# Attention and int4 feed-forward block: value products in blocks, whole-number feed-forward weights, another order of VectorE's work

## What was changed

- Value products: instead of one step's products in each step, the four steps of a query tile are multiplied in one block (in steps 6 and 2). The turned probabilities get 4 buffers instead of 2. The values lie in 4 slots in rotation, and ScalarE's copy of the previous tile's values goes.
- Feed-forward: a @ b is no longer made. The quantised weights are kept as whole numbers times a power of two in one f16 half; per tile there are 8 products instead of 12, and one for the low-rank part. The low-rank part is made per group in 16 small products (y @ a, in halves), one ScalarE and one VectorE operation.
- The order of several pieces over the steps changes on TensorE, ScalarE and VectorE: the remote projection from step 2 to 0, the latent queries from step 6 to 4, the gates to the end of step 3, and on VectorE the statistics, normalisation, gating and the feed-forward's end.
- In the drain, the last two groups' feed-forward goes to the two score banks.

```diff
 # TensorE
-                        mm = pe.matmul(ps_loc[HD * h:HD * h + HD, c * P:c * P + P], vals[:, p, j + side, f:f + HD],
-                                       prob_t[:, s % 2, side, h, :], start=(side == 0), stop=(side == 1))
+                        mm = pe.matmul(ps_loc[HD * h:HD * h + HD, c * P:c * P + P],
+                                       vals[:, v_slot(p, j + side - 1), f:f + HD],
...
-                    mm = three(ring_bank(g, "ffn", j)[:], lambda s, k: yT[:, s, k, j * P:j * P + P],
-                               lambda s, k: wffn[:, s, k, :], KC)
+            def low_rank(g):
...
+                    for n in range(KC // 2):
+                        for part in range(2):
+                            for half in range(2):
+                                for pair in range(2):
+                                    k, at = 2 * pair + n, HD * (2 * half + pair)
+                                    block = 4 * part + 2 * half
+                                    mm = pe.matmul(ring_bank(g, "lr")[at:at + HD, 0:GTOK],
+                                                   lr_a[:, k, block:block + 2, :].rearrange("p s r -> p (s r)"),
+                                                   yT[:, part, k, :], start=(n == 0 and part == 0),
+                                                   stop=(n == 1 and part == 1))
+            def ffn_whole(g, j):
...
+                    for k in range(KC):
+                        for part in range(2):
+                            pe.matmul(ffn_bank(g, j)[:], yT[:, part, k, j * P:j * P + P], wffn[:, k, :],
+                                      start=(k == 0 and part == 0), stop=False)
+            def ffn_low(g, j):
...
+                    after(pe, lr_out, g - 1)
+                    ring_done(pe.matmul(ffn_bank(g, j)[:], lr_s[:, j * P:j * P + P], lr_b[:], start=False,
+                                        stop=True), "ffn")
                 between = [
-                    lambda: (turn_x(g, 0), turn_x(g, 1), pool_rows(g), values(g, 0)),
+                    lambda: (turn_x(g, 0), turn_x(g, 1), pool_rows(g), values(g, 0), remote(g, 0), remote(g, 1)),
                     lambda: (latent_scores(g), latent_v_turn(g), qk(g, 0), latent_kv(g)),
-                    lambda: (remote(g, 0), remote(g, 1), qk(g, 1)),
-                    lambda: (qk(g, 2), gates(g, 0), gates(g, 1)),
-                    lambda: (qk(g, 3), gate_rows(g, 0), gate_rows(g, 1)),
+                    lambda: qk(g, 1),
+                    lambda: qk(g, 2),
+                    lambda: (qk(g, 3), rq(g), gate_rows(g, 0), gate_rows(g, 1)),
                     lambda: (values(g, 1), ffn(g, 0), latent_turn(g)),
-                    lambda: (rq(g), ffn(g, 1), latent_out(g)),
+                    lambda: ffn(g, 1),
                     lambda: (project(g, 0), project(g, 1)),
                 ]
...
-                    turn_a()
-                    a_times_b(0), a_times_b(1)
-                    pe.wait_ge(ab_copied, 1)
-                    a_times_b(2), a_times_b(3)
...
-                    for act_on, back in ((turn, 2), (attend, 3)):
-                        at = steps_of(g, p, s, back)
-                        if is_group(at[0]):
-                            act_on(*at)
+                    if s == 2 and is_group(g - 1):
+                        for c in range(NC):
+                            attend(g - 1, 1 - p, NC + c)
+                    if s == 6:
+                        for c in range(NC):
+                            attend(g, p, c)
+                        latent_out(g)
+                    at = steps_of(g, p, s, 2)
+                    if is_group(at[0]):
+                        turn(*at)
+                    if s == 3:
+                        gates(g, 0), gates(g, 1), low_rank(g)
 # TensorE, the drain
-                ffn(g + 1, 0), project(g + 1, 0), turn_y(g + 1, 1), project(g + 1, 1), ffn(g + 1, 1), turn_y(g + 2, 0)
-                turn_y(g + 2, 1), ffn(g + 2, 0), ffn(g + 2, 1)
+                ffn_whole(g + 1, 0), project(g + 1, 0), turn_y(g + 1, 1), low_rank(g + 1), project(g + 1, 1)
+                ffn_low(g + 1, 0), ffn(g + 1, 1), turn_y(g + 2, 0), ffn_whole(g + 2, 0), turn_y(g + 2, 1)
+                low_rank(g + 2), ffn_whole(g + 2, 1), ffn_low(g + 2, 0), ffn_low(g + 2, 1)
 # ScalarE
-            def copy_ab(k):
...
-            def carry(g):
...
-            def scale_ab():
...
-            def ffn_high(n):
...
+            def low_rank_high(g):
...
+                    act.activation(lr_s[:], ring_bank(g, "lr")[:, 0:GTOK], ACT.Copy, scale=lr_scale[:]).then_inc(lr_hi, 1)
 # GpSimd
-                        (1, 0): [lambda: low_half_on_pool(pool, "ffn", 0)],
-                        (1, 1): [lambda: low_half_on_pool(pool, "ffn", 1)]}
 # VectorE
-            def quantise_add():
+            def quantise_take():
                 for n, w in enumerate(w_ffn):
-                    dve.wait_ge(ab_scaled, n + 1)
-                    dve.scalar_tensor_tensor(w, w, ROUND, ab[n], ALU.subtract, ALU.add).then_inc(w_ffn_done, 1)
+                    dve.tensor_scalar(wffn[:, n * HALF:n * HALF + HALF], w, ROUND, col(up, FFN), ALU.subtract,
+                                      ALU.mult).then_inc(ffn_ready, 1)
+            def low_rank_low(g):
...
+                    dve.scalar_tensor_tensor(lr_s[upper], ring_bank(g, "lr")[upper, 0:GTOK], 1.0 / INNER, lr_s[upper],
+                                             ALU.mult, ALU.subtract).then_inc(lr_out, 1)
-                        lambda: (qk_high(g, 0), latent_kv(g)),
-                        lambda: (qk_high(g, 1), stats_x(g)),
-                        lambda: (qk_high(g, 2), gated(g, 0), gated(g, 1), latent_invert(g)),
-                        lambda: (qk_high(g, 3), values(g, 1), norm_x(g)),
-                        lambda: None,
-                        lambda: (latent_parts(g), finish(g, 1), residual(g, 0), stats_y(g - 1, 0), residual(g, 1))]
+                        lambda: (qk_high(g, 0), latent_kv(g), stats_x(g)),
+                        lambda: qk_high(g, 1),
+                        lambda: (low_rank_low(g), gate_parts(g, 0), gate_parts(g, 1), qk_high(g, 2), latent_invert(g)),
+                        lambda: (qk_high(g, 3), values(g, 1), norm_x(g, 0)),
+                        lambda: (norm_x(g, 1), finish(g, 0)),
+                        lambda: (latent_parts(g), residual(g, 0), stats_y(g - 1, 0), residual(g, 1))]
...
             prepared = {(0, 0): [lambda: take_tops(2)], (0, 3): [third_scales], (0, 5): [quantise_clip],
-                        (0, 7): [gate_weights, quantise_round, quantise_add]}
+                        (0, 7): [gate_weights, quantise_round], (1, 0): [quantise_take], (1, 1): [low_rank_weights]}
```

More of the change, by code:

```diff
@@ L70 @@
     ("v", 0, 0), ("vt", 0, 0), ("v", 1, 0), ("rem", 0, -1), ("rem", 1, -1), ("ls", 0, 0), ("yt", 0, -2),
[L71 to L74, removed]
+    ("gate", 0, -1), ("gate", 1, -1), ("yt", 1, -2), ("rep", 0, -1), ("rep", 1, -1), ("lr", 0, -2), ("ffn", 0, -2),
+    ("ffn", 1, -2), ("lt", 0, 0), ("lo", 0, 0), ("out", 0, -1), ("out", 1, -1), ("rem", 0, 0), ("rem", 1, 0),
+    ("gate", 0, 0), ("rep", 0, 0), ("gate", 1, 0), ("yt", 0, -1), ("rep", 1, 0), ("out", 0, 0), ("yt", 1, -1),
+    ("lr", 0, -1), ("out", 1, 0), ("yt", 0, 0), ("yt", 1, 0), ("lr", 0, 0)]
+TURNED = 4
+V_TILES = 4
 X_BY_PE = 2
@@ L114, in preln_block @@
         wout = sb("wout", [P, 2, KC, D], F16)
-        wffn = sb("wffn", [P, 2, KC, D], F16)
+        wffn = sb("wffn", [P, KC, D], F16)
+        lr_a = sb("lr_a", [P, KC, 8, RANK], F16)
+        lr_b = sb("lr_b", [P, D], F16)
+        lr_scale = sb("lr_scale", [P, 1], F32)
+        lr_pick = sb("lr_pick", [P, 1], F32)
+        lr_s = sb("lr_s", [P, GTOK], F16)
         gate_l = sb("gate_l", [P, HD], F32)
@@ L221, in preln_block @@
[L221 to L228, removed]
+        ones = spare(0)
+        zeros = spare(1).rearrange("p (j l) -> p j l", j=GT_TILES)
+        tiny = spare(2).rearrange("p (c h f) -> p c h f", c=NC, h=HQ)
@@ new lines, in preln_block, with narrow @@
+        a_rows = spare(4).rearrange("p (k r) -> p k r", k=KC)
+        b_rows, low_rows, same_head, gcol, halves, in_half = (spare(n) for n in range(5, 11))
+        before_gates = gate_h[:].bitcast(F32)
+        def narrow(first, n):
+            return before_gates[:, first:first + n]
+        bound, pow2, inv2, rem_top, qk_max, ffn_max, out_sum, topcol, tops = (
+            narrow(first, n) for first, n in ((0, 11), (11, 11), (22, 11), (33, 1), (34, KC), (38, 2), (40, 2), (42, 1),
+                                              (43, 13)))
@@ L230, in bank @@
+        amax, diag = gate[:, 0:P], gate[:, P:2 * P]
+        up = sb("up", [P, 11], F32)
+        down = sb("down", [P, 11], F32)
+        int4 = sb("int4", [P, 4], F32)
+        int4_step, int4_inv, ab_top, b_scale = (int4[:, n:n + 1] for n in range(4))
         def bank(name):
@@ L264, in preln_block @@
                   "rout": [(wrout, w_rout, ROUT)],
```

(145 more changed lines are left out.)

179 lines of the change are left out of this document (76 added, 103 removed), and 4 rows, old and new, of the table RING.

## What the kernel has to compute

```
def reference(x, ...):                       # per core x: 2048 x 512, f32
    xn = layernorm(x)
    q, k, v = split(xn @ qkv_w + qkv_b)      # 16 heads of 32
    local  = softmax over the last 128 keys (q k^T / sqrt(32)) @ v
    pooled = mean of xn over 32-token chunks # 64 latent tokens
    rk, rv = split(pooled @ rkv_w + rkv_b);  rq = xn @ rq_w + rq_b
    remote = softmax over earlier chunks (rq rk^T / sqrt(32)) @ rv @ rout_w + rout_b
    g = sigmoid(local @ gl_w + remote @ gr_w)             # per head and token
    x = x + (g * local + (1 - g) * remote) @ out_w + out_b
    y = layernorm(x)
    step = max|W| / 7;  Wq = clip(round(W / step), -8, 7) * step     # W: 512 x 512
    return x + y @ Wq + bias + (y @ a) @ b                # a: 512 x 16, b: 16 x 512
```

## The kernel as it stood

| what | value |
| --- | --- |
| median of 3 runs | 451.2 us (450.95 to 453.01) |
| the profiled execution's own time | 451.32 us |
| its span (slowest core, core 1) | 449.6 us |
| spans of the 8 cores | 443.4 to 449.6 us |
| TensorE busy | 399.8 us, 89% of the span |
| VectorE busy | 370.4 us, 82% |
| ScalarE busy | 318.3 us, 71% |
| GpSimd busy | 289.3 us, 64% |
| chain of waits, by engine | TensorE 72%, ScalarE 14%, VectorE 8% |
| TensorE busy in 0 to 50 us | 24.37 us |
| TensorE busy in 400 to 425 and 425 to 450 us | 21.74 and 18.42 us |

### Its profile

One profiled execution on the slowest core, in us unless ns is written; L12 is line 12 of the kernel. 1 busy time (PEld: TensorE's weight loads), 2 busy tenths in 40 slices (PEclk: granted clock), 3 DMA queues, 4 the chain that ended last, 5 costly groups with the idle time before them and its releaser, 6 DMA issues.

```text
span 449.6 us, 11633 instructions; the slowest of 8 cores (443.4 to 449.6 us)
## 1 busy us (share of the span) xinstructions
PE 399.8 (89%) x4234; PEld 274.5 (61%) x4234; DVE 370.4 (82%) x739; ACT 318.3 (71%) x992; POOL 289.3 (64%) x283
## 2 busy tenths in 40 slices
PE   0475989588989999999999999999999999799785
PEld 0363577357855886578657865786578655655432
DVE  5888659978797989898989888988897969979552
ACT  1544759988995698569856985698658975997411
POOL 4983104746775777578757875778566746846872
PEclk9997689888998999999999999999999999989799
DMA  7984301351025322762155124522343232000301
GB/s 201 288 224 121 95 2 45 85 118 39 25 66 105 115 56 63 137 125 48 48 138 146 43 54 120 156 43 63 96 118 48 72 95 72 1 2 2 93 26 70
DMA packets 45897, 38.95 MB, mean 87 GB/s; under 512 B 29888, under 2 KB 30912, under 8 KB 45840
## 3 DMA queue, kind: packets, MB, share of 16 engines
q1 hardware_dynamic: 43872, 38.03, 33.1%
q0 software_dynamic: 416, 0.17, 0.3%
q10 hardware_dynamic: 1552, 0.01, 0.2%
HBM read 15.64 MB, written 4.19 MB: 44 GB/s over the span
## 4 chain that ended last, share of the span: by engine, by line
PE 72%; ACT 14%; DVE 8%; issue 3%; DMA 2%; POOL 1%; SPq 0%; DVEq 0%; ACTq 0%
PE wide L548 46%; PE ps_loc L594 7%; PE ps_pt L579 6%; ACT prob L900 5%; PE ps_prev L562 4%; PE ps_own L570 2%; PE wide L751 2%; DMA stage<-L_attn_qkv_w 2%; ACT qk_f L928 1%; ACT prob L891 1%; DVE qk_max L1300 1%; PE wide L698 1%; PE wide L761 1%; DVE prob L1465 1%; PE wide L675 1%
## 5 line engine op out<-in xcount | busy, mean ns | idle before, releaser
L900 ACT ACTIVATE prob<-prob,ebias,scales 128x128 f32<-128x128 f32 x256 | 123.2, 482 | 2.1
L1224 POOL TENSOR_TENSOR prob<-prob,pinv 128x512 f32<-128x512 f32 x64 | 66.8, 1043 | 83.2 <-DVE pinv L1474 76.8
L548 PE MATMUL wide<-xT,wqk 128*128 128x256 f16 x768 | 95.2, 284 | 4.2 <-DVE wqk L403 4.1
L548 PEld LDWEIGHTS wide<-xT,wqk 128*128 128x128 f16 x768 | 77.6, 102 | 15.8 <-DVE wqk L403 4.1
L1481 DVE TENSOR_TENSOR prob_t<-ps_pt,sides_t 128x1024 f32<-128x1024 f32 x64 | 77.1, 1205 | 10.7 <-PE ps_pt L579 10.6
L891 ACT ACTIVATE prob<-ps_prev 128x512 f32<-128x512 f32 x60 | 35.4, 589 | 50.6 <-PE ps_prev L565 50.6
L1157 POOL TENSOR_TENSOR qk_s<-qk_f,qk_s 128x512 f16<-128x512 f32 x32 | 38.2, 1194 | 31.3 <-DVE qk_s L1557 31.3
L1465 DVE COPY_PREDICATED prob<-own_mask,ps_own 128x512 f32<-128x512 int32 x64 | 46.5, 726 | 7.7 <-ACT prob L891 4.6
L900 ACT ACTIVATION_READ_ACCUMULATOR prob<-prob,ebias,scales 128x1 f32 x256 | 47.8, 187 | 0.0
L548 PE MATMUL wide<-wffn,yT 128*128 128x512 f16 x192 | 47.7, 403 | 0.0
L1469 DVE TENSOR_REDUCE negm<-prob 128x4 f32<-128x512 f32 x64 | 43.9, 686 | 2.2
(11 more groups left out here) (239 smaller groups left out, 803.7 us busy)
## 6 DMA issues: line engine op xcount, KB each, us to landing
q_st<-qk_s SPq DMA_DIRECT2D x96, 64.0 KB, 2.0
k_st<-qk_s SPq DMA_DIRECT2D x96, 64.0 KB, 2.0
xin<-L_attn_x SPq DMA_DIRECT2D x8, 512.0 KB, 4.4
stage<-L_attn_x SPq DMA_DIRECT2D x8, 512.0 KB, 5.0
y<-stage SPq DMA_DIRECT2D x16, 256.0 KB, 2.2
stage<-L_attn_qkv_w SPq DMA_DIRECT2D x4, 512.0 KB, 9.2
vals<-L_attn_qkv_w SPq DMA_DIRECT2D x1, 1024.0 KB, 16.8
prob_t<-L_attn_rkv_w SPq DMA_DIRECT2D x1, 512.0 KB, 11.3
```

The lines of the kernel that those rows point to most:

```text
L548: mm = pe.matmul(outp, lhs(a, k), rhs(b, k), start=(t == 0), stop=(t == len(terms) - 1))
L900: ins = act.activation(prob[:, slot(g, s), h, :], prob[:, slot(g, s), h, :], ACT.Exp, scale=s_exp, bias=ebias[:, s % 2, h:h + 1], accum_ou ...
L1224: pool.tensor_tensor(prob[:, slot(g, s)], prob[:, slot(g, s)], pinv[:, s % 2].unsqueeze(2).to_broadcast([P, HQ, P]), ALU.mult).then_inc(no ...
```

## Forecast, written ahead of the run

The prediction took TensorE to set the pace between 146 and 330 us. Its terms, 6.5 (full groups) + 3 (start) + 2 (scaling) + 3 (first full group and drain) = 14.5 us off 451.2, gave 437 us, range 428 to 446.

## Timing with the edit

The kernel now needs 6.1% more time.

The changed kernel takes 479.7 us in the median (478.5 us at best) against 452.3 us: 1.061 times as long, interval 1.059 to 1.063. A change that was forecast to save 14 us costs 27.

The account below looks back on a forecast made before the run.

Parts of the forecast that it names:

- The step that failed: Between 146 and 330 us, each TensorE instruction removed wins time if VectorE follows; 1.3 us a group, 6.5 us over five.
- The slower case that was named: VectorE's new work and order makes TensorE wait 2 us a group, more than the 1.3 won: 456 us; slower: 0.06.
- The full groups: Feed-forward 0.6 us and value products 0.7 us a group: 1.3 us over five full groups, 6.5 us.
- The value products: In runs of four steps about 0.14 us a step falls away, 1.1 us a group; 0.7 counted.
- The new low-rank products: Sixteen 256-column feed-forward products a group cost between 0.65 and 1.9 us; 0.8 taken, leaving 0.6 us won a group.
- The start: The low-rank factors' product leaves the chain from 43.29 to about 48 us; 3 of the 5 us counted.
- The 2 us forecast for the scaling of that product: Outside the full groups, scaling the low-rank factors' product, 1.13 us for one of two, goes: 2 us won.
- The first full group and the drain: ScalarE and GpSimd lose the feed-forward weight splitting: 3 us won; against it, last tiles pass ScalarE and VectorE once more.

## Afterwards

### Why the prediction was wrong

The forecast was 437 us (428 to 446) from 451.2; measured are 479.7 us against 452.3.

**The main cause.** The change puts VectorE's end of the feed-forward for the first tile of a group (tile 0) a step later, behind half of the normalisation of x. SyncE issues the store of that tile ahead of the twelve transfers of the next group's keys (K), in a list worked strictly in order, which the diff does not touch. So K came late: TensorE waited 18.6 us in five groups ahead of a group's first scores, and after the long waits ran partly at half clock (after a wait of 5.0 us, twelve products took 5.28 us instead of 2.75). With K issued ahead of the store, and nothing else altered, the changed kernel took 456.4 us; with VectorE's piece put back in its old step instead, 453.0 and 454.0 us. Either takes back 23 us or more of the 27.

**The step that failed** is "Each TensorE instruction removed there is time won, as long as VectorE follows", said of the full groups. VectorE did follow: with K first it was busy 42.86 of 46 us and TensorE ran at clock 1.00. What was left out is the third party, a transfer queue that waits for VectorE's result before it does something TensorE needs. And even with that wait away, the step does not hold: with K first TensorE was busy 13.2 us less than before (386.6 against 399.8), about what the forecast hoped to save, but idle 17.5 us more (67.3 against 49.8 us of the span), and the kernel stayed 4 us slower. The slower case that was named, TensorE waiting for VectorE at 2 us a group, 456 us, had the right engine as the origin but neither the way nor the size. The trace of before held the warning: K landed only 1.8 us before TensorE wanted it, an estimate from the end of its issue and the 1.56 us that the last transfer took behind that in the changed kernel. Moving the same piece one step later in the old kernel made the store 2.4 us later and cost about 2 us, by a single time; in the changed kernel K's issue lost 5.3 us against TensorE's arrival.

**The full groups: 1.3 us a group forecast.** The work shrank as forecast or better. The value products, made in blocks of four steps, fell from 0.65 to 0.49 us of busy time a step, 1.3 us a group where 0.7 was counted; leaving the blocks out, with K first in both, cost 7.3 us. The new low-rank products took 0.62 us a group where 0.8 was taken. But with the wait for K away, the groups follow each other in 45.4 us against 45.8 to 46.0 before: about 0.5 us a group came through. TensorE was busy 44.57 of 46 us instead of all 46: three short waits came with the new order, 0.6 us for the eviction of the remote projection, 0.5 us for the feed-forward's end, 0.3 us for that of the queries and keys. With VectorE's piece back in its old step the second of these is gone too, and the groups follow each other in 44.7 to 45.1 us. Work removed from the engine that sets the pace is won only until the next releaser is late.

**The start: 3 us forecast, nothing measured.** The forecast took 3 of the 5 us that the product of the low-rank factors held in the chain, as VectorE might then end last. It did: beside that product VectorE was splitting weights. In the changed kernel TensorE waits 6.2 us for that splitting and the first scores start at 60.3 us, before at 59.75 us. The 2 us forecast for the scaling of that product on ScalarE, which went, brought nothing either: from the first scores of all to those of the third group the run with K first needed 84.1 us, the kernel before 84.05.

**The first full group and the drain: 3 us won forecast, a loss measured.** From the last group's first scores to the end the run with K first needs 83.7 us, before 76.1. The forecast's 3 us rested on ScalarE and GpSimd losing the splitting of the feed-forward weights, with no measured time under it; it named the last tiles' extra pass through ScalarE and VectorE and did not price it. Two swaps in TensorE's order there brought nothing (455.7 and 456.0 us). Of the loss of 7.6 us, 3.6 us arise in the last group up to its sixth scores and 4.7 us in the last 23 us of the kernel, partly at half clock; what causes how much stays open.

### What to carry to other kernels

When an instruction is moved, look up who waits for its result, on the DMA queues as well as on the engines: a queue worked in order passes the delay on to every transfer behind, needed or not. Measure the slack of each transfer in the old trace (landing against first use) before moving what releases it, and keep loads that the pacing engine needs ahead of stores that nobody waits for. A wait of the pacing engine has to be priced with the clock that it may lose afterwards.

### What the runs showed of the hardware

Issuing twelve 64 KB transfers took SyncE 7.3 to 9.3 us, 0.61 to 0.77 us each, while one of them lands 2.0 us after its issue in the median. For the twelve in a row it is the issuing that counts: the last was there about 1.55 us after its issue ended. The Trainium skill's page "DMA: Bandwidth & Descriptors", section "Issuing engines are not separate DMA queues", says that the sequencer's time to start a transfer is usually small against the transfer; in these rows it was about a third of the 2.0 us, which is not small, and the measurement decides.

The same instruction costs a different time by what stands around it: sixteen 32-wide value products took 0.65 us of busy time alone in a step and 0.49 us in a block of 64.

An idle time of TensorE is not always paid twice: behind waits of 0.6 to 1.6 us (the old kernel with the piece moved) its granted clock was 1.00, behind waits of 3.5 to 5.3 us (the changed kernel) 0.50 to 0.69 in the next 5 to 6 us.
